# Fourteen constant products in place of seven ahead of TensorE's first work, in a two-layer cross-attention kernel on eight cores

**Profiler page.** The page is one execution under the profiler, slowest core; times in us unless marked ns, Lnnn a source line. Parts: engine busy times, 40 slices in busy tenths (PEclk is TensorE's granted clock), DMA queues, the critical chain, the costliest instruction groups (busy, mean ns, idle before and its releaser), DMA issues.

```text
span 224.1 us, 4775 instructions; the slowest of 8 cores (218.1 to 224.1 us)
## 1 busy us (share of the span) xinstructions
PE 211.6 (94%) x1576; PEld 176.4 (79%) x1576; DVE 157.3 (70%) x479; ACT 131.1 (59%) x389; POOL 62.1 (28%) x61
## 2 busy tenths in 40 slices
PE   7599999998999899999999989999999999999994
PEld 6399867565898655999998966888764999998883
DVE  0662799898999898967873825679897875445722
ACT  0365089991767989667556450428997295783200
POOL 1200011269114055402306011620423531453000
PEclk9769999999999999999999999999999999999999
DMA  5979972347558003987634491208013189310002
GB/s 140 287 200 299 294 240 97 94 94 218 159 102 252 26 3 101 256 255 226 220 117 148 127 334 60 90 4 275 10 47 95 49 314 338 129 69 0 0 0 94
DMA packets 18599, 32.83 MB, mean 147 GB/s; under 512 B 2320, under 2 KB 3088, under 8 KB 18576
## 3 DMA queue, kind: packets, MB, share of 16 engines
q1 hardware_dynamic: 18288, 32.22, 47.0%
q10 hardware_dynamic: 288, 0.32, 0.6%
HBM read 32.00 MB, written 0.52 MB: 145 GB/s over the span
## 4 chain that ended last, share of the span: by engine, by line
PE 63%; ACT 12%; DVE 11%; DMA 7%; issue 4%; POOL 0%; DVEq 0%; SPq 0%; ACTq 0%
PE banks L474 14%; ACT probs L647 7%; PE banks L491 7%; PE banks L478 7%; PE banks L482 6%; PE banks L480 6%; PE banks L492 6%; PE banks L493 6%; DMA w_raw<-in_weights 4%; PE banks L488 4%; PE banks L501 2%; DMA x<-in_x 2%; PE banks L566 2%; ACT probsT L657 2%; ACT w_hi L615 2%
## 5 line engine op out<-in xcount | busy, mean ns | idle before, releaser
L803 DVE TENSOR_TENSOR w_lo<-w_raw,w_hi 128x512 fp32r<-128x512 f32 x62 | 43.7, 726 | 17.6 <-ACT w_hi L615 17.6
L615 ACT ACTIVATE w_hi<-w_raw 128x512 fp32r<-128x512 f32 x79 | 46.8, 626 | 11.8 <-DMA w_raw<-in_weights 8.9
L647 ACT ACTIVATE probs<-probs,mn 128x128 f32<-128x128 f32 x96 | 37.2, 392 | 15.7 <-DVE mn L855 15.6
L474 PE MATMUL banks<-src,w_raw 128*128 128x128 f32 (+1 forms) x296 | 38.1, 289 | 0.8 <-issue 0.8
L474 PEld LDWEIGHTS banks<-src,w_raw 128*128 128x128 f32 x296 | 36.7, 201 | 2.6 <-DVE src L784 1.2
L979 POOL TENSOR_TENSOR w_lo<-w_raw,w_hi 128x512 fp32r<-128x512 f32 x17 | 22.6, 1337 | 35.5 <-ACT w_hi L615 35.5
L987 POOL TENSOR_TENSOR probs<-probs,rsum 128x512 f32<-128x512 f32 x10 | 11.2, 1120 | 59.8 <-DVE rsum L864 59.8
L491 PE MATMUL banks<-w_hi,h_hi 128*128 128x512 f32 x62 | 25.4, 409 | 1.1 <-DVE h_lo L934 1.1
L492 PE MATMUL banks<-w_lo,h_hi 128*128 128x512 f32 x62 | 24.3, 392 | 0.0
L493 PE MATMUL banks<-w_hi,h_lo 128*128 128x512 f32 x62 | 24.2, 390 | 0.0
L711 ACT ACTIVATE h_raw<-banks,cols 128x256 f32<-128x256 f32 x32 | 14.1, 467 | 12.3 <-PE banks L482 8.7
(11 more groups left out here) (98 smaller groups left out, 367.7 us busy)
## 6 DMA issues: line engine op xcount, KB each, us to landing
w_raw<-in_weights SPq DMA_DIRECT2D x112, 256.0 KB, 4.3
rows<-in_rows SPq DMA_DIRECT2D x5, 256.0 KB, 4.7
enc<-in_enc SPq DMA_DIRECT2D x2, 256.0 KB, 8.3
out<-x SPq DMA_DIRECT2D x4, 128.0 KB, 1.8
x<-in_x ACTq DMA_DIRECT2D x1, 256.0 KB, 5.0
x<-in_x SPq DMA_DIRECT2D x1, 256.0 KB, 4.8
mask<-in_mask SPq DMA_DIRECT2D x1, 128.0 KB, 8.2
mask<-in_mask SPq DMA_DIRECT2D x1, 64.0 KB, 7.4
```

The source lines that it names most:

```text
L474: last = nc.tensor.matmul(dst, w[:, block(c)], whole[:, c, at], start=(c == 0), stop=(c == KC - 1))
L615: nc.scalar.activation(w_hi[:, W_SLOT[chunk], :], w_raw[:, RAW_SLOT[chunk], :], ACT.Copy)\
L647: e = nc.scalar.activation(part, part, ACT.Exp, bias=mn[:, t, j:j + 1], scale=-1.0, accum_out=sums[:, t, j:j + 1])
L803: nc.vector.tensor_tensor(w_lo[:, W_SLOT[chunk], :], w_raw[:, RAW_SLOT[chunk], :], w_hi[:, W_SLOT[chunk], :].bitcast(F32), ALU.subtract).t ...
```

**Starting point.**

| What | Core 0 | Core 1 | Core 3 | Core 7 |
|---|---|---|---|---|
| Span, us | 224.1 | 218.4 | 218.9 | 218.1 |
| Mean granted TensorE clock | 0.984 | 0.998 | 1.000 | 0.998 |
| First transposes of the norm start, us | 8.50 | 6.86 | 7.61 | 6.93 |
| First queries start, us | 11.35 | 9.56 | 10.31 | 9.63 |
| First split keys start after the float32 queries (L478), us | 18.00 | 14.02 | 14.77 | 14.09 |
| First scores start (L566), us | 25.9 | | 22.9 | 22.2 |

**Reference program.**

```python
ln_out = layernorm(hidden_states, ln1_s, ln1_b)
q, k, v = jnp.split(ln_out @ w_qkv + b_qkv, 3, axis=-1)
ctx = merge_heads(attention(split_heads(q), split_heads(k), split_heads(v), ltor_mask))
x = hidden_states + ctx @ w_ao + b_ao
...  # cross-attention: k, v from encoder_states, with a norm of x ahead of q
x = x + cross_out
mlp_out = gelu(layernorm(x, ln3_s, ln3_b) @ w1 + b1) @ w2 + b2
```

**Change tried.** The number of constant products goes from 7 to 14, and they get a function of their own. The value products of a cross-attention wait for the one encoder piece that they read, in place of all four.

```diff
-DUMMIES = 7
+DUMMIES = 14
...
-            def await_source(kind, g, batches, whole):
+            def await_source(kind, g, batches, whole, c=None):
                 l = source_norm(kind, g)
+                if l is None and c is not None:
+                    if whole:
+                        pe.wait_ge(enc_loaded[c // 2], 16)
+                    else:
+                        pe.wait_ge(*did(name("EL", c)))
+                    return
                 if l is None:
...
-                await_source("V", g, [b], chunk in WHOLE_CHUNKS)
+                await_source("V", g, [b], chunk in WHOLE_CHUNKS, c)
...
+            def no_use(step):
+                nc.tensor.matmul(banks[:, 7, 0:TOK], probs[:, 0, 0:P], probs[:, 0, 0:TOK], start=True, stop=True)
...
             pe.wait_ge(ones_done, 1)
-            for _ in range(DUMMIES):
-                nc.tensor.matmul(banks[:, 7, 0:TOK], probs[:, 0, 0:P], probs[:, 0, 0:TOK], start=True, stop=True)
+            for n in range(DUMMIES):
+                no_use(name("D", n))
             pe.wait_ge(ident_done, 2)
```

More of the change, by code:

```diff
@@ L597, in _ @@
                     LAST_PIECE[(kind_of(s), *numbers(s)[:2])] = numbers(s)[2]
+            def no_use(step):
+                nc.tensor.matmul(banks[:, 7, 0:TOK], probs[:, 0, 0:P], probs[:, 0, 0:TOK], start=True, stop=True)
             pe.wait_ge(ones_done, 1)
-            for _ in range(DUMMIES):
-                nc.tensor.matmul(banks[:, 7, 0:TOK], probs[:, 0, 0:P], probs[:, 0, 0:TOK], start=True, stop=True)
+            for n in range(DUMMIES):
+                no_use(name("D", n))
             pe.wait_ge(ident_done, 2)
-            doing = {"K": keys_queries, "Q": keys_queries, "q": batch_queries, "V": values, "S": scores, "T": turn,
+            doing = {"D": no_use, "K": keys_queries, "Q": keys_queries, "q": batch_queries, "V": values, "S": scores, "T": turn,
                      "A": contexts, "O": project, "Z": norm_turn, "H": hidden, "h": batch_hidden, "F": share}
```

**Estimate beforehand.** TensorE (94% busy) was taken as the bound once x arrives, its real work's start and clock deciding. Scores near 24.8 to 25.1 us plus 196 or 198, plus 1.8, gave 223 to 225; predicted 223.9 us, range 222.4 to 226.0.

**After the run.** Run time went up by 7.5%.

The changed kernel takes 243.73 us (median of 4; 242.9 to 243.97), against 226.24 us before: a ratio of 1.0748, 95% interval 1.0714 to 1.0782. It is slower by 7.5%, where 223.9 us was predicted.

A forecast was written before the change was run, and what follows sets the result against it.

The forecast's parts named there:

- The added products end near 9.5 us on core 0 and 9.9 on core 1 and delay all cores: Before the first norm's transposes: seven more products add 3.0 to 3.1 us, delaying transposes 1.0 us (core 0) and 3.0 (core 1).
- The queries start near 12.2 and 12.6 us and take 4.70 us at full clock: First queries, cores 0 and 1: start 2.70 us after the transposes, end near 16.9 and 17.3, 1.1 and 0.7 us earlier.
- The end follows the first scores after 196 to 198 us: From first scores (near 24.8 and 25.1 us) to the end: 196 us on cores 1, 3, 7 or 198 on 0, 6.
- The strongest way to a slower time is that the clock falls to half level in the gap, 227.3 us: Gap during ScalarE's table load: clock falls, 1.0 us delay stays unpaid, 227.3 us; slower by over 0.2% had chance 0.14.
- The narrower wait of the value products changes nothing: Value products of a cross-attention: no effect, because a key product ahead of them already waits for all four encoder pieces.
- The sum for a clock that stays: Whole kernel: scores near 24.8 and 25.1 us plus 196 or 198 end at 221 to 223; plus 1.8 gives 223 to 225.
- Cores 0 and 6 need 198 us behind the scores, cores 1, 3 and 7 need 196: From the scores' start to each core's end: 198 us on cores 0 and 6, 196 on cores 1, 3 and 7.

**Why the prediction was wrong.**

The main cause of the loss is a fall of TensorE's granted clock to 0.81 for 160 us of the run, from about 16.8 us on. Under fourteen constant products it needs the pause of 1.2 to 1.6 us for which TensorE stands still between the transposes of the first norm and the first queries. With four further constant products in that pause, and nothing else altered, the kernel took 226.81 us and the clock fell on 0 of 40 pairs of neighbouring cores (0-1, 2-3, 4-5, 6-7; a pair counts as fallen when the mean clock of both is below 0.9); with the pause open 13 of 16 pairs fell and it took 243.73 us. A pause was there before the change too, and seldom did harm. That the seven added products make it harmful by bringing the cores to it at full clock and nearly together is likely, and not shown.

| Constant products | Pause ahead of the queries | Pairs at the lowered clock | Median us |
|---|---|---|---|
| 7 (before) | open | 7 of 180 | 226.24 |
| 7, with the narrower wait | open | 1 of 40 | 226.20 |
| 10 | open | 1 of 40 | 225.51 |
| 14 (the change) | open | 13 of 16 | 243.73 |
| 14, of the value 0 | open | 14 of 16 | 244.08 |
| 21 | open | 16 of 16 | 247.56 |
| 14, and 7 more on cores 1, 3, 5 and 7 | open | 3 of 16 | 242.0 (232.54 to 253.12) |
| 14, and 7 more on cores 0, 1, 4 and 5 | open | 11 of 20 | 249.87 |
| 7, and 7 behind the transposes | filled | 0 of 40 | 226.90 |
| 14, and 4 behind the transposes | filled | 0 of 40 | 226.81 |

The 180 pairs of the first row are of executions beside the later kernels, with medians of 226.61, 227.03 and 227.19 us. The two kernels with 7 more products on some cores read the core's number first, which costs them some 4 us.

Point by point:

- *The added products end near 9.5 us on core 0 and 9.9 on core 1 and delay all cores.* Right: they end at 9.75 and 9.98 us.
- *The queries start near 12.2 and 12.6 us and take 4.70 us at full clock.* Right: 12.26 and 12.49 us on cores 0 and 1, and 4.73 us on both. The saving of about 2 us on core 0's queries was real.
- *The end follows the first scores after 196 to 198 us.* This is the step that failed. It took for granted that a clock which is full when the queries end stays full, and the clock fell to 0.81 instead. Against core 0 with the pause filled (222.5 us, clock 1.000), core 0 after the change (240.2 us) starts its scores 0.7 us later (25.6 against 24.9), takes 15.6 us more from the first to the last of them (144.0 against 128.4), and 1.4 us more from there to the end: 17.7 us in all, of which 15.6 lie wholly in the stretch at 0.81. These two stretches, pause filled and pause open (us, then busy time of PE, PEld, DVE, ACT and POOL, granted clock, DMA share, GB/s):

```profile
24.90:153.30 128.40, 125.21 (x1002) 102.51 (x1005) 102.03 (x334) 84.50 (x269) 40.17 (x35) 1.00 0.56 152
25.60:169.60 144.00, 143.54 (x1001) 118.64 (x1005) 102.87 (x334) 85.98 (x274) 39.98 (x35) 0.81 0.52 135
```

Were all of those 128.4 us bound by TensorE's clock, they would have grown by 29.6 us (to 16/13 of the time, 13/16 being the 0.81). TensorE's waits took up only 2.7 us of that: it stood idle for 3.2 us at full clock and for 0.5 at 0.81. The rest is that its work grew by less than the clock fell, from 125.2 us of busy time to 143.5, by 15%. Groups of four 128x256 records, for one, follow each other every 0.48 us at full clock and every 0.53 at 0.81.
- *The strongest way to a slower time is that the clock falls to half level in the gap, 227.3 us.* Wrong in kind and in size. I looked for a fall to 0.5 that ends once TensorE is busy, since that was the only one in the trace, and not for one that comes while TensorE is fully busy.
- *The narrower wait of the value products changes nothing.* Right for the loss: alone it measured a ratio of 0.9971 (0.9946 to 0.9997), a gain of 0.3% if any.
- *The sum for a clock that stays.* Pairs that kept their clock after the change ended at 220.6 to 223.8 us, inside the 221 to 223 forecast or within 0.8 us of it. But with the pause filled the slowest core ended at 223.5 to 225.5 us in nine of ten executions, and the ratio was 0.9988: nearly all of the forecast gain of 1% was missing even at full clock. The four further products are not to blame, for the queries follow the transposes after 2.67 us with the pause filled and open alike on core 0. In the profile of 226.07 us each core ends 196.0 to 198.4 us behind its first scores, as forecast. The forecast of 223.9 us took the middle of the cores, where the slowest one counts; by its own terms that core would end at 223.1 us and the time be 224.9. The remaining 1.2 us are 0.3 of a later first score (25.4 us), 0.1 behind it and 0.8 between span and time (2.6 in place of 1.8).
- *Cores 0 and 6 need 198 us behind the scores, cores 1, 3 and 7 need 196.* The two values hold, but they do not belong to those cores. With the pause filled cores 6 and 7 start their queries at 11.94 and 11.99 us and end at 220.5 and 223.0. The difference arises near 70 us, where ScalarE waits for a chunk of weights, first on core 6 and then on core 7:

```profile
69.22 0.63 ACT L627 ACTIVATE w_hi<-w_raw 128x512 fp32r<-128x512 f32 x1 [0.39 <-DMA w_raw<-in_weights]
71.17 0.63 ACT L627 ACTIVATE w_hi<-w_raw 128x512 fp32r<-128x512 f32 x1 [2.29 <-DMA w_raw<-in_weights]
```

The chunk comes 1.95 us later on core 7, and its TensorE then stands still for 1.84 us ahead of its next key products, which wait for a copy by ScalarE. An equal start does not take such a delay away. In the other pairs this wait is at most 0.6 us, and where their difference arises is open.

What is shown and what is not. Filling the pause removes the fall; this is shown. That pairs fall with constants of 0 as with 1 is shown too. That the cores must also start about together is only supported. With ten products the pause stays open and 21 of 40 pairs kept full clock on both cores, but 1 pair fell. The queries start spread over 3 us there, though this is read from one execution, in which no pair had both cores at full clock. With seven more products on the odd cores only, 3 of 16 pairs fell; with them on whole pairs instead, the pairs left at 14 fell 9 times in 10. Against it stand the pairs with 21 products in that last kernel: as close together, pause open, 2 of 10. With 21 on all cores 16 of 16 fell, so neighbours that have fallen already, or that stand apart in time, seem to spare a pair; no run isolates this. And in the kernel with seven more products on whole pairs, two partners left at 14 started their queries 2.0 us apart and both fell, within 0.5 us of one another.

The length of the pause is a rival. It was 0.7 to 1.15 us over the cores before the change and 1.63 us on seven of the eight after it, where the transposes run without a wait for the norm. Length alone is not enough, for with more products on some cores it was 1.63 us on all eight, and there the clock fell on 3 of 16 pairs and on 11 of 20. No run changes it alone. Nor does any run show why a clock that fell stays low for 160 us.

The Trainium skill, page "TensorE: Matmul & The Clock Gate", section "Seeing it yourself", describes a peak-current limiter that takes a whole die to 13/16 of the clock once three of its cores run dense matmuls. The level agrees: 13/16 is 0.8125, and the rows have 0.81. The condition does not: in the profile before the change no core fell to 0.81, and their mean clocks were 0.984 to 1.000 with TensorE busy for 94% of core 0's span. The measurement decides here. The reach differs as well, since one pair of a die fell and the other did not. And the page has it hold while the load lasts, where here it ended after 160 us under an unchanged load. By that page's rule constants of 0 or 1 do not trip it; the runs agree in so far as 0 and 1 fell alike and the fall came only during real products.

**What to carry to other kernels.**

Constant products that keep TensorE warm can cost far more than their own time: on a kernel for all cores read the granted clock of every core over the whole run, and look for a level between half and full that lasts, not only for half clock in the gaps. If the warm-up brings all cores to full clock, leave no short pause between it and the first dense stage; here four more products in a pause of 1.2 to 1.6 us took back 17 us. And change how long a warm-up is only with several executions at hand, for ten products measured 225.51 us and fourteen 243.73.

**What the runs showed of the hardware.**

- A lowered clock of 0.81 strikes pairs of neighbouring cores (0-1, 2-3, 4-5, 6-7) and not dies: with 21 products on cores 0, 1, 4 and 5 the profile has 0-1 and 4-5 at 1.00 and 2-3 and 6-7 at 0.87 to 0.88 in the mean. In no execution did one core of a pair fall without the other, even where their queries started 2.0 us apart.
- It begins while TensorE is fully busy, about 4.5 us behind the start of the queries on core 0 both with 14 and with 21 products, and up to 8.3 us behind it in other profiles. It lasts 159 to 164 us in every profile that has it. Two executions of the kernel before, of 251.28 and 251.16 us, have cores at a mean clock of 0.81 to 0.82, which by these numbers means 0.81 for nearly the whole span; neither was profiled.
- The two cores of a pair do not end together even with equal starts and full clocks: 220.5 and 223.0 us, after a wait for a chunk of weights of 0.39 us on the one and 2.29 us on the other.
- Reading the core's number on TensorE at the start put its first product off from 1.19 us to between 4.2 and 6.3 us, and by a different time on each core.
